# Three more tables by one-hot products in the last two tiles of a recommendation tower

## The diff under test

Three tables of 1,250 rows (4, 8 and 9) are gathered for tiles 0 to 13 as before, and for tiles 14 and 15 they are looked up by one-hot products of 256 columns, ten steps for each table. Tiles 14 and 15 then have 14 gathers and four groups of transposes each. The three tables are loaded and split in the place of four early tables' halves during the last full set. Of the 30 steps 24 stand in the loop's last pass (tiles 12 and 13), behind the groups of transposes and the Gram halves, and the last six stand in the first layer of pair 6, in the place of five filler products. ScalarE places the three results with `place_late`; in tile 14 it calls `hidden` ahead of `place_fixed`.

```diff
+SETTLED = (2, 12, 17, 18, 19, 20, 24, 25, 0)
+LATE = (4, 8, 9)
+ONE_HOT = SETTLED + LATE
 CHUNKS = (8,) * 8 + (10,)
+LATE_CHUNKS = 10
 OH_K = 125
 EVEN = 112
-GATHERED = tuple(f for f in range(F) if f not in ONE_HOT)
-NO, NG = len(ONE_HOT), len(GATHERED)
+GATHERED = tuple(f for f in range(F) if f not in ONE_HOT) + LATE
+NO, NG, N_LATE = len(SETTLED), len(GATHERED), len(LATE)
 FIRST = tuple(sum(CHUNKS[:k]) for k in range(NO + 1))
 STEPS = FIRST[NO]
+ALL_STEPS = STEPS * NB + LATE_CHUNKS * N_LATE
 RING = 6
 N_STAGED = 9
+N_EARLY = 4
+ACT_MAKES = range(1, 7)
...
+LAST_GROUPS = (4, 4, 3, 3)
+N_GROUPS, N_LAST_GROUPS = len(GROUPS), len(LAST_GROUPS)
+LAST_TWO = NT - 2
+def groups_of(tile):
+    return LAST_GROUPS if tile >= LAST_TWO else GROUPS
+def rows_of(tile, g):
+    at = sum(groups_of(tile)[:g])
+    return slice(at, at + groups_of(tile)[g])
+def group_number(tile, g):
+    if tile >= LAST_TWO:
+        return N_GROUPS * LAST_TWO + N_LAST_GROUPS * (tile - LAST_TWO) + g
+    return N_GROUPS * tile + g
+def rows_due(tile, g):
+    full = min(tile, LAST_TWO - 2 + tile % 2) // 2 + 1
+    late = 1 if tile >= LAST_TWO else 0
+    return GROUPS[g] * full + (LAST_GROUPS[g] if late else 0)
...
+LATE_GAPS = {"turn_a0": 2, "turn_a1": 2, "turn_a2": 2, "turn_a3": 2, "turn_a4": 2, "gram_a0": 1, "gram_a1": 1,
+             "turn_b0": 2, "turn_b1": 2, "turn_b2": 2, "turn_b3": 2, "turn_b4": 2, "gram_b0": 1, "gram_b1": 1}
+LAST_STEPS = 6
...
     if u >= NP - 2:
-        return STEPS * NB
-    names = list(GAPS)
+        return STEPS * NB + sum(LATE_GAPS.get(n, 0) for n in names[:names.index(name) + 1])
...
-    return GAPS[name][u % 2] if u < NP - 2 else 0
+    return GAPS[name][u % 2] if u < NP - 2 else LATE_GAPS.get(name, 0)
...
+        def done_with(chunks):
+            return STEPS * (NB - 1) + FIRST[(chunks + 2 * CHUNKS[0] - 1) // (2 * CHUNKS[0])]
+        with ExitStack() as arrival:
+            late_table = [sb(f"late_table{e}", [OH_K, LATE_CHUNKS, D], F32, arrival) for e in range(N_LATE)]
+        for e in range(N_LATE):
+            low[NO + e] = sb(f"low{NO + e}", [OH_K, LATE_CHUNKS, D], F32R)
+        for e in range(N_LATE):
+            high[NO + e] = sb(f"high{NO + e}", [OH_K, LATE_CHUNKS, D], F32R)
...
+                if 0 <= e < N_LATE:
+                    load_late(e)
...
+            def load_late(e):
+                sp.wait_ge(onehot_used, done_with(LATE_CHUNKS * (e + 1)))
+                load_table(sp, NO + e)
...
+                    wide = SET
+                    if q >= NO * NB:
+                        wide, columns = PAIR, columns[:, 0:PAIR]
+                    nc.tensor.matmul(found[q % 2][:, 0:wide], high[k][:, c, :], columns,
                                      start=(c == 0), stop=False)
-                    nc.tensor.matmul(found[q % 2][:], low[k][:, c, :], columns,
-                                     start=False, stop=(c == CHUNKS[k] - 1)).then_inc(onehot_used, 1)
...
-                        if v >= NP - 2:
+                        if v == NP - 2:
+                            look_up(ALL_STEPS - LAST_STEPS, ALL_STEPS)
+                        elif v > NP - 2:
                             stay_busy(5)
...
             turn(NT - 2, 3)
-            turn(NT - 2, 4)
...
             turn(NT - 1, 3)
-            turn(NT - 1, 4)
...
+                if k >= NO:
+                    act.wait_ge(onehot_used, done_with(LATE_CHUNKS * (N_LATE + k - NO + 1)))
+                source = table[k][:, 0:CHUNKS[k], :] if k < NO else late_table[k - NO][:]
+                nc.scalar.copy(high[k][:], source).then_inc(high_ready, 1)
...
+            def place_late(tile):
+                act.wait_ge(lookup_kept, NO * NB + N_LATE)
+                at = TILE * (tile % 2)
+                nc.scalar.copy(embed[tile % 2][:, :, NG - N_LATE:NG],
+                               fixed[:, 0:N_LATE, 2, at:at + TILE].rearrange("p f n -> p n f")
+                               ).then_inc(fixed_placed, 1)
...
+                if a == LAST_TWO - 4:
+                    split_high(NO)
...
             keep_turned(NT - 2, 0)
             move_slots(v, 0)
             move_slots(v, 1)
+            keep_lookups(ALL_STEPS - LAST_STEPS, ALL_STEPS)
+            hidden(v, 0)
+            place_late(NT - 2)
+            hidden(v, 2)
             place_fixed(NT - 1)
-            hidden(v, 0)
-            hidden(v, 2)
+            place_late(NT - 1)
             keep_turned(NT - 2, 2)
-            keep_turned(NT - 2, 4)
             copy_slots(NT - 2, 0)
             second_layer(v)
...
-                    nc.vector.tensor_scalar(onehot[:, step % RING, :], ids,
+                    row = CHUNK_AT[chunks_of(k)] + c
+                    wide = SET if q < NO * NB else PAIR
+                    nc.vector.tensor_scalar(onehot[:, step % RING, 0:wide], ids[:, 0:wide],
                                             row_no[0:OH_K, row:row + 1], None, ALU.is_equal
                                             ).then_inc(onehot_ready, 1)
```

More of the change, by code:

```diff
@@ L21 @@
 NT, NP, NB = B // TILE, B // PAIR, B // SET
-ONE_HOT = (2, 12, 17, 18, 19, 20, 24, 25, 0)
+SETTLED = (2, 12, 17, 18, 19, 20, 24, 25, 0)
+LATE = (4, 8, 9)
+ONE_HOT = SETTLED + LATE
 CHUNKS = (8,) * 8 + (10,)
+LATE_CHUNKS = 10
 OH_K = 125
 EVEN = 112
-GATHERED = tuple(f for f in range(F) if f not in ONE_HOT)
-NO, NG = len(ONE_HOT), len(GATHERED)
+GATHERED = tuple(f for f in range(F) if f not in ONE_HOT) + LATE
+NO, NG, N_LATE = len(SETTLED), len(GATHERED), len(LATE)
 FIRST = tuple(sum(CHUNKS[:k]) for k in range(NO + 1))
 STEPS = FIRST[NO]
+ALL_STEPS = STEPS * NB + LATE_CHUNKS * N_LATE
 RING = 6
 N_STAGED = 9
+N_EARLY = 4
+ACT_MAKES = range(1, 7)
 N_IDS = 3
-ACT_MAKES = range(1, 7)
-ORDER = GATHERED + ONE_HOT + (F, F) + GATHERED[0:4]
+ORDER = GATHERED + SETTLED + (F, F) + GATHERED[0:4]
 NF = len(ORDER)
@@ L54 @@
 GROUPS = (4, 4, 3, 3, 3)
-GROUP_AT = tuple(sum(GROUPS[:g]) for g in range(len(GROUPS)))
-N_GROUPS = len(GROUPS)
+LAST_GROUPS = (4, 4, 3, 3)
[14 more added lines that the diff above has]
+    return GROUPS[g] * full + (LAST_GROUPS[g] if late else 0)
 GAPS = {"turn_a0": (1, 1), "turn_a1": (1, 1), "turn_a2": (1, 1), "turn_a3": (1, 1), "turn_a4": (4, 5),
@@ L64 @@
         "gram_b0": (2, 0), "layer_2": (2, 0), "gram_b1": (5, 0), "layer_3": (4, 0)}
+LATE_GAPS = {"turn_a0": 2, "turn_a1": 2, "turn_a2": 2, "turn_a3": 2, "turn_a4": 2, "gram_a0": 1, "gram_a1": 1,
+             "turn_b0": 2, "turn_b1": 2, "turn_b2": 2, "turn_b3": 2, "turn_b4": 2, "gram_b0": 1, "gram_b1": 1}
+LAST_STEPS = 6
 def steps_by(u, name):
+    names = list(GAPS)
     if u >= NP - 2:
-        return STEPS * NB
-    names = list(GAPS)
+        return STEPS * NB + sum(LATE_GAPS.get(n, 0) for n in names[:names.index(name) + 1])
     done = sum(GAPS[n][u % 2] for n in names[:names.index(name) + 1])
@@ L76, in gap @@
 def gap(u, name):
-    return GAPS[name][u % 2] if u < NP - 2 else 0
+    return GAPS[name][u % 2] if u < NP - 2 else LATE_GAPS.get(name, 0)
 def table_end(q):
+    if q >= NO * NB:
+        return STEPS * NB + LATE_CHUNKS * (q - NO * NB + 1)
     return STEPS * (q // NO) + FIRST[q % NO + 1]
@@ L90, in step_place @@
 def step_place(step):
+    if step >= STEPS * NB:
+        e, c = divmod(step - STEPS * NB, LATE_CHUNKS)
+        return NO + e, c, NO * NB + e
     at = step % STEPS
@@ L94, in step_place, with chunks_of @@
     return k, at - FIRST[k], NO * (step // STEPS) + k
+def chunks_of(k):
+    return CHUNKS[k] if k < NO else LATE_CHUNKS
 CHUNK_AT = {OH_CHUNKS: 0, 10: OH_CHUNKS}
@@ L159, in build @@
         dense_t = sb("dense_t", [128, B], F32)
-        high = [sb(f"high{k}", [OH_K, CHUNKS[k], D], F32R) for k in range(NO)]
-        low = [sb(f"low{k}", [OH_K, CHUNKS[k], D], F32R) for k in range(NO)]
         first_ids = sb("first_ids", [NO, SET], F32R)
@@ L181, in build, with halves @@
         ident = sb("ident", [128, 128], F32)
+        high, low = [None] * (NO + N_LATE), [None] * (NO + N_LATE)
+        def halves(k, stack):
+            high[k] = sb(f"high{k}", [OH_K, CHUNKS[k], D], F32R, stack)
+            low[k] = sb(f"low{k}", [OH_K, CHUNKS[k], D], F32R, stack)
+        for k in range(N_EARLY, NO):
+            halves(k, ctx)
+        with ExitStack() as early:
+            for k in range(N_EARLY):
+                halves(k, early)
+        def done_with(chunks):
[6 more added lines that the diff above has]
+            high[NO + e] = sb(f"high{NO + e}", [OH_K, LATE_CHUNKS, D], F32R)
+        sb("rest", [OH_K, 2 * (FIRST[N_EARLY] - LATE_CHUNKS * N_LATE), D], F32)
         with ExitStack() as preparation:
@@ L216, in build @@
         ids_loaded = [sem(f"ids_loaded{i}") for i in range(N_IDS)]
-        table_loaded = [sem(f"table_loaded{k}") for k in range(NO)]
+        table_loaded = [sem(f"table_loaded{k}") for k in range(NO + N_LATE)]
         high_ready = sem("high_ready")
@@ L268, in load_table @@
         def load_table(engine, k):
-            rows = tables[ONE_HOT[k]].rearrange("(p c) d -> p c d", c=CHUNKS[k])
```

(115 more changed lines are left out.)

## What the kernel has to compute

```
e  = stack([tbl_f[ids[:, f]] for f in range(26)], axis=1)     # 2048 x 26 x 128
sd = einsum('bfd,bd->bf', e, dense)                           # row times dense vector
ss = einsum('bfd,bgd->bfg', e, e)                             # row times row
z  = concatenate([dense, sd, ss[:, iu, ju]], axis=1)          # pairs above the diagonal
h  = concatenate([z, dense], axis=1)
h  = maximum(h @ W_top1 + b_top1, 0.0)                        # 607 -> 512
h  = maximum(h @ W_top2 + b_top2, 0.0)                        # 512 -> 256
y  = h @ W_top3                                               # 256 -> 1
```

## Where the time went without the edit

| what | value |
|---|---|
| time, median of 3 runs | 386.92 us (386.11 to 388.83) |
| the profiled execution's own time | 388.3 us |
| its span in the trace | 386.5 us |
| TensorE (PE) busy | 338.9 us, 88% |
| TensorE weight loads (PEld) busy | 270.7 us, 70% |
| VectorE (DVE) busy | 207.6 us, 54% |
| ScalarE (ACT) busy | 171.8 us, 44% |
| GpSimd (POOL) busy | 280.6 us, 73% |
| 272 gathers on GpSimd (L344) | 279.5 us busy, 83.4 us idle between them, of which 81.1 us issue |
| one-hot compare on VectorE (L797), 290 of them | 130.8 us, 496 ns each |
| copies of looked-up rows into `embed` on ScalarE (L608, 128x1152 and two other forms) | 17 of 2137 ns |

### Its profile

The page is one execution under the profiler, slowest core; times in us unless marked ns, Lnnn a source line. Parts: engine busy times, 40 slices in busy tenths (PEclk is TensorE's granted clock), DMA queues, the critical chain, the costliest instruction groups (busy, mean ns, idle before and its releaser), DMA issues.

```text
span 386.5 us, 12629 instructions
## 1 busy us (share of the span) xinstructions
PE 338.9 (88%) x5551; PEld 270.7 (70%) x5551; DVE 207.6 (54%) x488; ACT 171.8 (44%) x346; POOL 280.6 (73%) x285
## 2 busy tenths in 40 slices
PE   1899998899998699999996899979997495988976
PEld 0677776678886488878884687858885374876765
DVE  1999985687474556396553556385442311232431
ACT  3688461556154524274243614256144513461531
POOL 6878787777777777777777777777777777777500
PEclk9999999999999899999999699999999577899999
DMA  7992466433332223342333233342222222222100
GB/s 139 237 237 54 129 213 220 112 77 97 85 81 61 73 78 81 80 109 79 76 78 82 56 78 81 80 106 52 49 56 55 53 56 56 51 54 58 49 3 3
DMA packets 18643, 33.59 MB, mean 87 GB/s; under 512 B 8111, under 2 KB 8751, under 8 KB 18589
## 3 DMA queue, kind: packets, MB, share of 16 engines
q0 software_dynamic: 8704, 17.84, 19.1%
q1 hardware_dynamic: 9454, 14.88, 14.0%
q10 hardware_dynamic: 432, 0.07, 0.1%
HBM read 32.77 MB, written 0.01 MB: 85 GB/s over the span
## 4 chain that ended last, share of the span: by engine, by line
PE 67%; POOL 15%; issue 7%; DMA 6%; ACT 4%; DVE 1%; SPq 0%; ACTq 0%; DVEq 0%
PE found L367 17%; PE found L369 16%; POOL gathered L344 15%; PE gram L402 10%; PE acc L444 8%; PE turned L388 6%; PE acc L454 6%; DMA gathered<-in_tbl,index_all 4%; PE acc L427 2%; ACT zpairs L627 2%; DMA table<-in_tbl 1%; ACT embed L595 1%; PE acc L376 1%; ACT dense_t L654 0%; DVE low L777 0%
## 5 line engine op out<-in xcount | busy, mean ns | idle before, releaser
L344 POOL DMA_INDIRECT gathered<-in_tbl,index_all x272 | 279.5, 1028 | 83.4 <-issue 81.1
L797 DVE TENSOR_SCALAR onehot<-ids_row,row_no 125x512 fp32r<-125x512 int32 (+1 forms) x290 | 130.8, 496 | 14.0 <-PE found L369 13.3
L367 PE MATMUL found<-onehot,high 125*128 125x512 f32 x290 | 126.7, 437 | 4.1 <-DVE onehot L797 4.0
L369 PE MATMUL found<-onehot,low 125*128 125x512 f32 x290 | 116.5, 402 | 0.0
L367 PEld LDWEIGHTS found<-onehot,high 125*128 125x128 f32 x290 | 56.1, 193 | 15.7 <-DVE low L777 4.7
L402 PEld LDWEIGHTS gram<-embed 128*32 128x32 f32 x4096 | 46.3, 112 | 24.6 <-issue 22.5
L388 PE MATMUL turned<-ident,gathered 128*128 128x128 f32 x272 | 44.3, 283 | 21.7 <-DMA gathered<-in_tbl,index_all 19.1
L369 PEld LDWEIGHTS found<-onehot,low 125*128 125x128 f32 x290 | 56.5, 195 | 9.0
L402 PE MATMUL gram<-embed 128*32 128x27 f32 x4096 | 54.7, 198 | 8.5 <-issue 3.7
L388 PEld LDWEIGHTS turned<-ident,gathered 128*128 128x128 f32 x272 | 33.0, 144 | 35.4 <-DMA gathered<-in_tbl,index_all 23.5
L819 DVE COPY_PREDICATED slots<-mask,gram 128x192 f32<-128x192 int32 x32 | 11.9, 373 | 82.6 <-ACT slots L621 79.2
(11 more groups left out here) (44 smaller groups left out, 185.5 us busy)
## 6 DMA issues: line engine op xcount, KB each, us to landing
ids_row<-in_one_hot_ids SPq DMA_DIRECT2D x27, 256.0 KB, 3.7
gathered<-in_tbl,index_all POOLq DMA_INDIRECT x272, 2.6
table<-in_tbl SPq DMA_DIRECT2D x8, 448.0 KB
w1p<-in_w_pairs SPq DMA_DIRECT2D x1, 768.0 KB
dense_t<-in_x_t SPq DMA_DIRECT2D x1, 768.0 KB, 8.4
table<-in_tbl SPq DMA_DIRECT2D x1, 560.0 KB
w<-in_w_top SPq DMA_DIRECT2D x1, 512.0 KB
table<-in_tbl SPq DMA_DIRECT2D x8, 52.0 KB
```

The lines of the kernel that those rows point to most:

```text
L344: nc.gpsimd.indirect_dma_start(gathered[:, tile % 2, r, :], None, tables[GATHERED[r]], bass.IndirectOffsetOnAxis(ap=index_all[:, tile, r:r ...
L367: nc.tensor.matmul(found[q % 2][:], high[k][:, c, :], columns, start=(c == 0), stop=False)
L369: nc.tensor.matmul(found[q % 2][:], low[k][:, c, :], columns, start=False, stop=(c == CHUNKS[k] - 1)).then_inc(onehot_used, 1)
L797: nc.vector.tensor_scalar(onehot[:, step % RING, :], ids, row_no[0:OH_K, row:row + 1], None, ALU.is_equal).then_inc(onehot_ready, 1)
```

## Measured

New time over old: 1.0114, so slower.

| kernel | time, median | ratio to before, 95% interval |
|---|---|---|
| before | 386.75 us (386.11 to 388.83, 4 runs) | |
| changed | 391.17 us (389.12 to 394.44, 4 runs) | 1.0114 (1.0072 to 1.0155) |

The account below looks back on a forecast made before the run. GpSimd's gathers set the pace until about 326 us, then a TensorE chain with ScalarE copies; 386.9 - 1.1 (tile 15) - 1.0 (clock) + 0.5 (two steps) + 0.5 (slower gathers) = 385.8, leaned to 385.4 us, range 382.0 to 389.0.

Parts of the forecast that it names:

- the sum itself: Whole kernel: 386.9 less 1.1 (tile 15) and 1.0 (clock), plus 0.5 (two steps) and 0.5 (slower gathers), giving 385.8 us.
- Less at tile 15: Tile 15, before its Gram: without the fifth group of transposes and the copy behind it, about 1.1 us less.
- Little at tile 14: Tile 14: little gain, as ScalarE's copies of table rows (2.1 and about 0.7 us) delay its third group's copy.
- A one-hot step of two matmuls costs 0.23 us: The 30 added steps on TensorE: two matmuls of 256 columns take 0.23 us a step, 7 us in all.
- The steps fill TensorE's waits around the last row of tile 13 and lift the clock, worth some 1.0 us behind it: Around the 325.97 us landing: 24 steps fill idle TensorE time and may lift clocks of 0.66 and 0.83, some 1 us.
- Slower gathers, 0.5 us, by the extra one-hots on VectorE: GpSimd's gathers: the extra one-hots on VectorE may slow them by some 0.5 us.
- The way to slower that was named: Three tables' splits delay tiles 10 and 11, low clock, copies hold tile 14's Gram: about 391 us; over 1% slower 0.09.
- The rest of the sum: Whole kernel: terms summing to 385.8 us from 386.9, leaned to 385.4 for later waits on rows that go.

## Afterwards

### Why the prediction was wrong

The prediction said 385.4 us, in a range of 382.0 to 389.0, and the changed kernel took 391.17 us against 386.75. The main cause is that TensorE ran out of instructions in the last two Gram halves, those of tile 15. Its stream is loaded in pieces of 256 instructions. The change moved the ends of the pieces to instructions 244 and 203 of these two halves of 256, and each half stopped in its middle until the next piece had arrived, for 2.67 and 1.71 us in the profiled execution. Nothing the change does to gathers, steps or copies is needed for this:

- With 100 instructions of small products added, in a wait for ScalarE, the changed kernel had no such stops and took 385.85 us, 0.9971 of the kernel before (0.9945 to 0.9997).
- With 88 such instructions in the kernel before, and nothing of the change, that one took 390.65 us, 1.0105 of itself (1.0060 to 1.0149), with idle stretches of 2.10 and 1.35 us at the same places.
- With 256 added, a whole piece, the changed kernel kept its stretches and took 394.09 us.

Point by point:

- **The step that failed** is the sum itself: 386.9 - 1.1 - 1.0 + 0.5 + 0.5 adds the durations of work that goes, comes or moves, and takes it that TensorE always has its next instruction. In the profiled execution the stretch from tile 15's first Gram half to the end went from 18.25 to 26.14 us, 7.9 us more. The two stops are 4.4 us of it. The rest is the clock: behind the first stop it was granted 0.50, the lower of its two levels (1.2 of 2.4 GHz), from 370.41 to 375.54 us, and 0.57 in the filler products behind the second. The second layer behind the first stop took 3.78 us and these filler products 3.98; in the changed kernel with 100 instructions added, which has no stops, they take 2.05 and 2.32 at 1.00. That is 3.4 us. This execution was the slowest of four, and the median rose by less, 4.4 us. This row carries the clock's half:

```profile
370.41:375.54 5.13, 4.59 (x31) 4.10 (x27) 0.94 (x3) 0.69 (x2) 0.00 (x0) 0.50 0.00 0
```

- **Less at tile 15.** About 1.1 us were forecast for the group of transposes that goes. From the transposes behind the first layer to the Gram half it took 2.65 us before and 1.77 after, 0.9 us less. This held.
- **Little at tile 14**, because ScalarE's copies of placed rows would delay the copy of the third group. This held: the same stretch went from 2.51 to 2.34 us, and TensorE waited 1.52 us in it for that copy, with the copies of placed rows ahead of it, 2.19 and 0.63 us long.
- **A one-hot step of two matmuls costs 0.23 us.** This held: the matmuls of 256 columns start 0.12 us apart.
- **The steps fill TensorE's waits around the last row of tile 13 and lift the clock, worth some 1.0 us behind it.** The filling held in part. TensorE waited 2.81 us for that row in the profile of the kernel before and not at all in that of the changed kernel, but 0.33 to 2.23 us in the four other profiles of the changed kernel (run again, or with products added behind this place). The gain behind it came. From the start of tile 13's last gather to tile 14's first Gram half it took 28.69 us in the kernel before and 28.68 in the kernel before with 88 instructions added, and 25.88 to 27.91 us in the five profiles of the changed kernel. How much of this is the clock is not shown.
- **Slower gathers, 0.5 us, by the extra one-hots on VectorE.** This was too small and named another work. From the first to the last gather of tiles 12 and 13 it took 41.4 and 41.7 us in the two profiles with none of the change, and 42.8 to 43.1 us in the five of the changed kernel. Two gathers stand out in all five: 2.2 and 1.7 us to the next one, instead of 1.25. Each starts while VectorE subtracts the high half of a late table from that table, as here in the changed kernel:

```profile
280.71 0.94 POOL L427 DMA_INDIRECT gathered<-in_tbl,index_all  x1 [0.30 <-issue]
281.45 1.49 DVE L892 TENSOR_TENSOR low<-late_table,high 125x1280 fp32r<-125x1280 f32 x1 [0.68 <-ACT high L637]
281.96 1.89 POOL L427 DMA_INDIRECT gathered<-in_tbl,index_all  x1 [0.30 <-issue]
```

- **The way to slower that was named** was that the splits of the three tables delay tiles 10 and 11, the clock stays low and tile 14's Gram is held. The splits did hold gathers, as just told, but the rest did not come: the clock was 1.00 from 320 to 340 us, and tile 14's Gram came no later behind tile 13's last gather. The outcome lay near the 391 us of this way, for another reason.
- **The rest of the sum** was near. Without the stops the change is worth 0.3% by the ratio (0.9971) and 0.2% by the medians (385.85 against 386.57 us), where the prediction gave 0.3 to 0.4%. That is partly luck, since the gathers cost more than forecast and the stretch behind tile 13's last gather gave back more.

The page "Runtime: NRT & Kernel Launch" of the Trainium skill says, under "Instruction fetch mechanics", that a stream comes in blocks of 16 KiB, or 256 instructions, and that the next is fetched while the current one runs. The trace agrees with the size: it has 44 packets of 16 KB, and the stops lie whole multiples of 256 instructions apart. The same section of the Trainium skill says that the cost of crossing a block is "mostly hidden". That does not hold in these Gram halves: 256 instructions are gone in 1.3 us there when nothing stops them, the packet alone took 0.9 to 1.4 us at the eight stops (two in each of four profiles: the changed kernel, the same again, the same with 256 instructions added, the kernel before with 88), and TensorE went on some 1.5 us after it had landed.

What stays open is what sets the start of a load. At all eight stops the piece ahead had begun in front of one of TensorE's waits for VectorE or ScalarE, and the load began 0.9 to 1.05 us after the first product behind this wait. In the profiled execution of the changed kernel this was 2.60 and 5.55 us after the first instruction of the piece ahead. Where tile 15 had no stop (the kernel before, and the changed kernel with 100 or 168 instructions added), the piece ahead began behind the wait, and the load began 0.64 to 1.20 us after its first instruction, early enough. So a wait near the front of a piece seems to hold back the load of the next; no run tried this alone. The place does not decide everything either: at instruction 3265, near 130 us, the kernel before with 88 instructions added stopped for 1.22 us, and the kernel before, whose stream is the same up to there, did not. And in tile 8 of the kernel before and the changed one a piece ends at instruction 251 of a Gram half without a stop of this size; its load began within 0.25 us of the start of the piece ahead.

### What to carry to other kernels

A wait with no releaser inside a block of one operation is a sign of an engine without instructions: look at whether the instruction queue moves a packet in it, and count instructions between such stops. Where a block runs through 256 instructions in about a microsecond, adding or removing a few instructions far ahead of it can cost more than the work itself. So a change is worth judging at two or three shifts of the stream: here the changed kernel took 1.0114 and, run again, 1.0163 of the kernel before, and 0.9971 with 100 instructions added. A few cheap products in an existing wait can move the stream, but they should not outlast the wait: 50 of them took 1.76 us and just filled it, and 84 took 2.84 us and held TensorE up by about 1 us. With those 84 the stops of tile 15 were gone too, but the kernel took 1.0004 of the one before; a new stop of 0.86 us in a second layer had a part in that.

One profile of each kernel misleads about what happens early: tile 12's transposes started at 295.08 us in the profile of the kernel before and at 292.74 in that of the changed kernel, which looks like a gain, but at 291.46 in the kernel before with 88 instructions added, whose stream is the same up to there.

### What the runs showed of the hardware

- A piece of 256 TensorE instructions is one packet of 16 KB, 0.9 to 1.8 us on its queue in the seven profiles, and TensorE continued 1.4 to 1.6 us after the landing in the eight stops of tile 15. The queue has 44 packets in the kernel before, and 45 when 188, 256 or 344 instructions have been added to it (the change with 100, 168 or 256 more).
- The clock falls with such a stop. It was granted 1.00 in the Gram half ahead of a stop of 2.67 us and 0.50 behind it, and the second layer behind took 3.78 us instead of 2.05. So the price of the stops was up to 1.8 times their length (7.9 us for 4.4).
- The small products that shift the stream, all of which write the same 27 columns, took 34 ns a matmul (2.84 us for 84), while the Gram products, of the same size but with places of their own, took 10 ns (1.23 us for 122). Why was not tried.
- A gather that started during a VectorE subtraction of 125x1280 elements took 1.89 us on GpSimd, where its neighbours took 0.94. The pattern came in all five profiles of the changed kernel; the cause was not tried.
